# Four dimensions laid side by side for the sums of a compressed interaction network

### What is the reference?

```python
for i, S in enumerate([128, 128, 128]):
    Wr = Ws[i].reshape(F0, h.shape[1], S)
    out = relu(einsum('bfd,bgd,fgs->bsd', x, h, Wr) + bs[i][None, :, None])
    if i != 2:
        h, direct = out[:, :S // 2], out[:, S // 2:]
    else:
        direct = out
    outs.append(direct)
z = sum(concatenate(outs, axis=1), axis=-1)
h = maximum(concatenate([z, dense_ctx], axis=1) @ W_top1 + b_top1, 0.0)
h = maximum(h @ W_top2 + b_top2, 0.0)
y = h @ W_top3
```

### Which lines change?

The evictions of the direct rows write row by row with the four dimensions of a row next to each other: consecutive elements of an eviction go to addresses four elements (16 bytes) apart, where they were contiguous. `sum_block` then reads its 512 elements contiguously, where it read with a distance of 128 elements; it writes its 128 sums four elements apart, and `sum_tile` reads contiguously as well. Counts of instructions, elements and buffers stay, and so does their order on each engine.

```diff
-        part01 = sb("part01", [P, BPT, P])
-        part2 = sb("part2", [P, BPT, P])
+        part01 = sb("part01", [P, P, BPT])
+        part2 = sb("part2", [P, P, BPT])
...
+            def by_dim(bank):
+                return bank.rearrange("p (d b) -> p d b", d=DB)
+
+            def by_row(direct):
+                return direct.rearrange("p (b d) -> p d b", d=DB)
...
-                    nc.scalar.activation(direct01[layer * HIDDEN:(layer + 1) * HIDDEN, r % 2, :],
-                                         bank[HIDDEN:LAYER, :], ACT.Relu,
+                    nc.scalar.activation(by_row(direct01[layer * HIDDEN:(layer + 1) * HIDDEN, r % 2, :]),
+                                         by_dim(bank[HIDDEN:LAYER, :]), ACT.Relu,
                                          bias=b_sb[HIDDEN:LAYER, layer:layer + 1]).then_inc(group_read, 1)
...
-                    nc.scalar.activation(direct2[:, :], bank, ACT.Relu,
+                    nc.scalar.activation(by_row(direct2[:, :]), by_dim(bank), ACT.Relu,
                                          bias=b_sb[:, layer:layer + 1]).then_inc(group_read, 1)
...
             def sum_block(direct, part, slot):
                 return nc.vector.tensor_reduce(
-                    part[:, slot, :], direct.rearrange("p (d b) -> p b d", d=DB), AX.X, ALU.add)
+                    part[:, :, slot], direct.rearrange("p (b d) -> p b d", d=DB), AX.X, ALU.add)
 
             def sum_tile(part, z):
-                return nc.vector.tensor_reduce(z[:, :], part[:, :, :].rearrange("p j b -> p b j"), AX.X, ALU.add)
+                return nc.vector.tensor_reduce(z[:, :], part[:, :, :], AX.X, ALU.add)
```

More of the change, by code:

```diff
@@ L618, in _ @@
             act.wait_ge(gathered, 16 * FIELDS)
-            by_dim = emb[:, :].rearrange("p (f d) -> p d f", d=DIM)
+            emb_by_dim = emb[:, :].rearrange("p (f d) -> p d f", d=DIM)
             rep = emb_rep[:, :, :].rearrange("p d (f j) -> p d f j", j=DELTAS)
             def copy_dims(lo, hi):
-                src = by_dim[:, lo:hi, :].unsqueeze(3).to_broadcast([P, hi - lo, FIELDS, DELTAS])
+                src = emb_by_dim[:, lo:hi, :].unsqueeze(3).to_broadcast([P, hi - lo, FIELDS, DELTAS])
                 return nc.scalar.activation(rep[:, lo:hi, :, :], src, ACT.Copy)
@@ L627, in _ @@
             for j in range(DELTAS):
-                nc.scalar.activation(wrapped[:, :, 0:FIELDS - j, j], by_dim[:, 0:DB, j:FIELDS],
+                nc.scalar.activation(wrapped[:, :, 0:FIELDS - j, j], emb_by_dim[:, 0:DB, j:FIELDS],
                                      ACT.Copy).then_inc(emb_wrapped, 1)
```

### What does the profiler show before the change?

The page is one execution under the profiler, slowest core; times in us unless marked ns, Lnnn a source line. Parts: engine busy times, 40 slices in busy tenths (PEclk is TensorE's granted clock), DMA queues, the critical chain, the costliest instruction groups (busy, mean ns, idle before and its releaser), DMA issues.

```text
span 2566.0 us, 32448 instructions
## 1 busy us (share of the span) xinstructions
PE 2419.5 (94%) x8188; PEld 1517.4 (59%) x8188; DVE 2273.7 (89%) x2500; ACT 1782.4 (69%) x2445; POOL 1972.5 (77%) x1207
## 2 busy tenths in 40 slices
PE   0699999999999999999999999999999999999999
PEld 0355565666656566666656666565666556566666
DVE  1679999999989999999999998999999899999994
ACT  1567777777767776767777676777777677677764
POOL 6768788787878878787887878788787887856560
PEclk9799999999999999999999999999999999999999
DMA  2544444443444444444444444444444444453330
GB/s 63 140 110 124 120 128 114 116 137 113 124 117 117 122 117 125 116 119 133 117 121 117 126 117 113 136 112 121 126 116 123 115 121 120 115 138 110 99 92 11
DMA packets 194592, 296.36 MB, mean 115 GB/s; under 512 B 41315, under 2 KB 55907, under 8 KB 194382
## 3 DMA queue, kind: packets, MB, share of 16 engines
q1 hardware_dynamic: 174582, 290.81, 40.6%
q0 software_dynamic: 19968, 5.15, 2.2%
q10 hardware_dynamic: 8, 0.01, 0.0%
HBM read 285.98 MB, written 9.84 MB: 115 GB/s over the span
## 4 chain that ended last, share of the span: by engine, by line
POOL 58%; issue 22%; DVE 9%; ACT 6%; PE 3%; DMA 1%; POOLq 0%; SPq 0%; DVEq 0%; ACTq 0%
POOL p_lo L486 36%; POOL emb L475 21%; DVE prod L829 5%; ACT p_hi L594 3%; ACT hid L564 2%; DVE d_lo L840 1%; PE acc L998 1%; DVE prod L809 1%; DVE stage L835 1%; DVE part L847 1%; ACT direct L577 0%; PE hid L1047 0%; PE hid L1049 0%; PE hid L1048 0%; PE acc L1063 0%
## 5 line engine op out<-in xcount | busy, mean ns | idle before, releaser
L486 POOL TENSOR_TENSOR p_lo<-prod,p_hi 128x1024 fp32r<-128x1024 f32 x576 | 1371.9, 2389 | 365.4 <-ACT p_hi L594 360.4
L829 DVE TENSOR_TENSOR prod<-hid,x_copy 128x1024 f32<-128x1024 f32 x1024 | 1227.2, 1214 | 111.4 <-POOL p_lo L486 94.9
L998 PE MATMUL acc<-prod,w_sb 128*128 128x512 f32 (+1 forms) x2688 | 1229.5, 593 | 1.2 <-ACT direct L577 1.1
L594 ACT ACTIVATE p_hi<-prod 128x1024 fp32r<-128x1024 f32 x576 | 608.1, 1056 | 253.3 <-DVE prod L829 242.7
L998 PEld LDWEIGHTS acc<-prod,w_sb 128*128 128x128 f32 (+1 forms) x2688 | 504.3, 190 | 465.4 <-issue 426.3
L564 ACT ACTIVATE hid<-acc,b_sb 32x512 f32<-32x512 f32 x1024 | 659.7, 644 | 130.9 <-DVE prod L829 110.2
L475 POOL DMA_INDIRECT emb<-tbl_in,ids_tile x624 | 597.6, 958 | 157.7 <-issue 128.6
L998 PE MATMUL acc<-p_hi,w_hi 128*128 128x512 f32 x1152 | 555.5, 482 | 19.6 <-ACT direct L577 11.2
L602 ACT ACTIVATE d_hi<-stage 128x512 fp32r<-128x512 f32 x512 | 305.7, 597 | 289.9 <-DVE stage L835 281.8
L998 PE MATMUL acc<-p_hi,w_lo 128*128 128x512 f32 x1152 | 452.4, 393 | 0.0
L998 PE MATMUL acc<-p_lo,w_hi 128*128 128x512 f32 x1152 | 366.3, 399 | 62.2 <-POOL p_lo L486 61.7
(11 more groups left out here) (67 smaller groups left out, 725.6 us busy)
## 6 DMA issues: line engine op xcount, KB each, us to landing
x_copy<-x_scratch SPq DMA_DIRECT2D x1280, 128.0 KB, 2.9
x_shift<-x_scratch SPq DMA_DIRECT2D x441, 234.0 KB
emb<-tbl_in,ids_tile POOLq DMA_INDIRECT x624
x_scratch<-x_t SPq DMA_DIRECT2D x64, 78.0 KB
x_scratch<-x_t SPq DMA_DIRECT2D x64, 40.0 KB
z_scratch<-z SPq DMA_DIRECT2D x32, 64.0 KB
x_copy<-w_split_in SPq DMA_DIRECT2D x1, 1664.0 KB
x_copy<-z_scratch SPq DMA_DIRECT2D x2, 768.0 KB, 5.8
```

The source lines that it names most:

```text
L486: nc.gpsimd.tensor_tensor(p_lo[:, at, :, :], prod[:, pos, :, :], p_hi[:, at, :, :].bitcast(F32), ALU.subtract).then_inc(lo_ready, 1)
L594: nc.scalar.activation(p_hi[:, index % P_RING, :, :], prod[:, pos, :, :], ACT.Copy).then_inc(hi_ready, 1)
L829: nc.vector.tensor_tensor(prod[:, slot, :, :], left.unsqueeze(1).to_broadcast([P, PAIR, COLS]), x_copy[:, r % XC, pair * PAIR:(pair + 1) * ...
L998: return nc.tensor.matmul(bank, w, rhs, start=first, stop=last)
```

### How fast was the old version?

| what | value |
|---|---|
| median time | 2565.95 us |
| profiled execution, its span | 2567.86 us, 2566.0 us |
| PE busy, granted clock | 94% of the span, 0.993 |
| DVE, POOL, ACT busy | 89%, 77%, 69% |
| sums of a block (L847), of a tile (L851), DVE | 128 in 135.8 us, 32 in 34.5 us |
| direct evictions, ACT: L577, L583 | 128 in 87.5 us, 64 in 43.5 us |
| chain that ended last | POOL 58%, issue 22%, DVE 9%, ACT 6%, PE 3% |

### Faster or slower?

Slower: a run takes 0.72% more time than it did.

The kernel took 2585.29 us (median of four runs, 2583.33 to 2586.52) against 2566.48 us before: a ratio of 1.0072, with a 95% interval of 1.0059 to 1.0085. It became slower by 18.8 us.

A forecast was written before the change was run, and what follows sets the result against it. It took TensorE, busy for 94% of the span, as the bound, with only its stalls to win; 2566 less 12 for the sums plus 4 for the evictions gave 2558 us, with a range of 2536 to 2586 us.

The forecast's parts named there:

- TensorE is near its limit and loses time by waiting for GpSimd, which waits for ScalarE's roundings: TensorE: busy 94% of the span; its longest named wait in the blocks, 61.7 us, is for GpSimd, which waits for ScalarE.
- The stride makes the sums slow, 0.38 us each: VectorE: if the stride causes 1061 against 683 ns, 128 block sums and 32 tile sums save 60 us of its work.
- Only one block sum of a round counts, at most 24 us, and half of it arrives: VectorE: only the sum directly before a product, its rounding and GpSimd counts, up to 0.38 us x 64; 12 us taken.
- The discount by half: VectorE's gain: about half of it was assumed to reach the end, 12 us off 2566.
- An eviction rises by 0.3 to 0.45 us: ScalarE's direct evictions: writing 16 bytes apart could make them half longer, judged by a strided instruction of 443 ns for 148 elements.
- The evictions take back 4 us: ScalarE's direct evictions: slower writes take back part of the sums' gain, charged as plus 4 us.
- One eviction of a round counts: ScalarE: one eviction per round stands ahead of GpSimd's saturated stretch, so up to 0.45 us x 64 = 29 us could return.
- The way to the other side, 2592 us: Strongest opposite case: sums stay near 1061 ns, evictions rise by 0.45 us and delay every rounding behind them, giving 2592 us.

### Why was the prediction wrong?

The main cause, shown: ScalarE's evictions that write 16 bytes apart in SBUF take 1187 ns instead of 683 ns, and these 0.5 us go straight to the end wherever GpSimd waits for the rounding that ScalarE does right behind them. A kernel with the spread evictions alone, its sums reading as before, was 49.5 us slower than the kernel before; one with the contiguous sums alone was 29.3 us faster; the change, with both, is 18.8 us slower.

- **TensorE is near its limit and loses time by waiting for GpSimd, which waits for ScalarE's roundings: right.** The wait of TensorE's weight loads for GpSimd moves with the time: 95.9 us before, 112.1 after the change (the kernel 18.8 us slower), 142.0 with the slower evictions alone (49.5 slower), 65.2 with the faster sums alone (29.3 faster).
- **The stride makes the sums slow, 0.38 us each: right.** They fell from 1061 to 678 ns; the tile sums from 1077 to 686 ns.
- **Only one block sum of a round counts, at most 24 us, and half of it arrives: the place was right, the size wrong.** With the faster sums alone every kind of round became shorter by at least 0.38 us, and the one with a tile sum directly behind that block sum by 0.69 us, which makes 29.3 us where the prediction's sum had 12. The discount by half came from no row, and the tile sums were put at nothing. The other block sum gives next to nothing, as the prediction had it: VectorE then waits 0.86 us for the rounding `d_hi` behind layer 0's eviction, where it waited 0.47 us before.
- **An eviction rises by 0.3 to 0.45 us: right in kind, a little small.** It rose by 0.50 us. The row it was read from, 443 ns for 148 elements, belongs to an instruction that reads 64 bytes apart and writes 12 bytes apart, so it priced the new writes only roughly.
- **The evictions take back 4 us: this is the step that failed.** The text itself priced one eviction per round at up to 29 us and then charged 4. On top of the faster sums the slower evictions cost 48.5 us (2585.29 against 2536.83 us). With layer 0's evictions alone made slow the kernel took 29.9 us more than with the faster sums alone: the price came whole, in every round.
- **One eviction of a round counts: wrong, there are two in half of the rounds.** With layer 1's evictions alone made slow it took 16.8 us more. All of that is in the rounds in which GpSimd already waits for the rounding behind them; in the others it is still gathering while ScalarE evicts and rounds. Layer 2's cost 2.2 us, hardly more than the spread of the runs. The terms then give -29.3 + 29.9 + 16.8 + 2.2 = +19.6 us, where +18.8 was measured.
- **The way to the other side, 2592 us, had the wrong condition.** It needed sums that stay slow; the sums became fast, and the kernel became slower all the same. Its sum is off as well: 2566 + 0.45 x 64 is 2595.

The measured time lies just inside the range that ended at 2586 us, but that is luck: the gain was put 17 us too low and the cost 44 us too low, and the direction came out the other way.

The Trainium skill, Advanced Engine Details and Errata, section Memory Cachelines, states that SBUF has lines of 16 bytes, that it takes at least two hits on a line to hide the latency, and that a different line at each access is penalized. The trace agrees for two of the strided accesses here: ScalarE's writes 16 bytes apart took 1187 ns where contiguous ones took 683 ns, and VectorE's reads 512 bytes apart 1061 ns where contiguous ones took 678 ns. For another, VectorE's 128 sums written 16 bytes apart, no penalty shows: 678 ns, and 686 ns for the tile sums that write contiguously. No run here tries another distance, so the length of a line is not shown.

### What carries over to other kernels?

When a layout is turned for the sake of its reader, price its writer at the new distance, and count for each writer what waits directly behind it: the same 0.5 us on ScalarE, 64 times, cost 29.9, 16.8 and 2.2 us here, by its place alone. A term that the rows price at 0.45 us per round goes into the sum at that price; a discount needs a row that shows the slack, as GpSimd's gathers do for layer 1 in half of the rounds. Look also for the loop order that puts the distance on the side where it is free: with the eviction walking row by row, which writes contiguously and reads PSUM 512 bytes apart, the same layout took 2535.76 us, 1.2% less than the kernel before.

### What did the runs show of the hardware?

- ScalarE reads PSUM 512 bytes apart as fast as contiguously: 681 ns for 128x512, 679 ns when contiguous. Writing to SBUF 16 bytes apart costs it 504 ns for 512 elements, about 1 ns each, and takes as long for 64 partitions as for 128 (1187 and 1186 ns).
- VectorE's reduction isn't slow in itself: contiguous, 512 elements take 678 ns, where a subtraction of 512 takes 684 ns. The 128 sums that it now writes 16 bytes apart cost nothing that shows: the tile sums, which write contiguously, take 686 ns.
